# One stage for the adjacency part, the router and the shared experts, and the context's rotation moved among the routed experts

## The chip, the cores and the metric

The kernel runs on one core of a Trainium2 chip. The metric is the device time of one execution in microseconds (us); less is better. Of the kernel before there are three timed executions and one that was recorded by the profiler.

## The reference

The input is x, 4 batches of 512 tokens with 512 numbers each, and a context of 4 x 512 tokens with 128 numbers each. Four blocks follow on each other, each with a residual. "ln" is a layer norm over the 512 numbers.

```python
# block 1: a learned adjacency of the context, blended with ln(x) as the raw one
sim = (ctx @ Wq.T) . (ctx @ Wk.T)          # 512 x 512 for each batch, scaled
A = sigmoid(sim) * (sim >= the 153rd largest of its row)
A = (A + A.T) / 2
x = x + (1 - g) * ln(x) + g * A
# block 2: experts on h = ln(x)
x = x + sum over the best 2 of 8 routed experts (352 inner units each, weighted)
      + shared(h)        # silu(h @ sw1.T) * (h @ sw3.T) @ sw2.T, 704 inner units
# block 3: latent attention, 16 heads; keys and values come from the context,
# rotated by position: ctx * cos + rotate_half(ctx) * sin
x = x + attention(ln(x), ctx)
# block 4: a gated network with 2048 inner units
x = x + ffn(ln(x))
```

## The kernel before

The program is a row of stages, each a block of its own: inside one the five engines run their own queues and meet at semaphores, and between two all engines wait for each other. In the big matmuls every operand is split into two fp16 halves, a high one (a copy made by ScalarE) and a low one (the difference, made by VectorE), and a product is three fp16 matmuls (`split_matmuls`, lines 149 to 156).

- `stage_adjacency` (line 204): blocks 1 and the norm ahead of block 2, batch after batch. For a batch TensorE makes the projections and four tiles of similarities in fp32 (`similarities`, L650 and L655), ScalarE copies them out, VectorE searches the 153rd largest value of each row: four probes and a recount, each of four counting instructions (L510, L542) and a dozen tiny ones, then the largest eight of what is left (L552, L554) and a pick (L556 to L565). It masks (L606), scales x (L618), adds A (L622) and, after TensorE's transposes (L699), A transposed (L627); statistics (L94, and of the next batch L484, L487), normed rows (L120), the low halves of the transposed rows (L133). The order on each engine is written out by hand, one loop turn per batch. Beside it runs a preparation for block 3, four heads per batch: TensorE folds a head's weights (L673, L677, L680), ScalarE copies out (L448 to L460), POOL makes the low halves (L393 to L395), SP loads each head (L299 to L304) and stores pairs (L334 to L337). POOL also rotates the context, two pieces per batch (L401 to L406), and SP stores them. SP writes zeros over the experts' input rows (L342).
- `stage_router` (line 720): VectorE picks two experts for each token and computes each row's place in a list sorted by expert; ScalarE writes all normed rows anew (L780).
- `stage_ffn` with tag f0 (line 1120): the shared experts in two groups of 352 inner units, padded to 384. For each group and batch, three pieces of 128 inner units: 12 matmuls for the gate and 12 for the up part; silu on ScalarE (L1205), and on VectorE the product (L1254), the high half (L1262) and the low half (L1264); then 36 matmuls down and four additions to x (L1239). Weights are split on the way in (L1174, L1178). POOL meanwhile scatters all rows to the experts' input by 32 indirect DMAs (L1819).
- `stage_experts` (line 885): 39 tiles of 128 rows, each with the weights of one expert. POOL splits the weights of experts 1 to 7 (L973, L974, L976) in the first part of the stage and has nothing after that.
- `stage_combine`, `stage_attention` and `stage_ffn` with tag f1 are blocks 3 and 4.

Of the kernel before, what the change touches and what calls it, by code (L numbers as in the profile page):

```python
# [11 lines left out]
P = 128  # L12
# [3 lines left out]
C = 128  # L16
# [187 lines left out]
def stage_adjacency(nc, keep, d, scratch, gate_w, mv1, rstd1, s8):  # L204
    with ExitStack() as ctx:
        sc = Scope(nc, ctx)
        ctxT = sc.sb("ctxT", [P, B, S])
        wq, wk = sc.sb("wq0", [P, P]), sc.sb("wk0", [P, P])
        gam = sc.sb("gam", [P, 8])
        GR, GS, OMG, HG = (gam[:, i:i + 1] for i in range(4))  # L210
        gate_raw = sc.sb("gate_raw", [P, KD, E])
        gate32 = sc.sb("gate32", [P, KD, E])
        QT, KT = sc.sb("QT", [P, S]), sc.sb("KT", [P, S])
        sim = sc.sb("sim", [P, 2, NT, S])
        A = sc.sb("A", [P, NT, S])
        hit = sc.sb("hit", [P, NT, S], mybir.dt.uint8)
        rest = sc.sb("rest", [P, NT, D])
        xn = [rest[:, i, :] for i in range(NT)]
        lo_t = sc.sb("lo_t", [P, NT])
        step = sc.sb("step", [P, NT])  # L220
        probe = sc.sb("probe", [P, NT])
        cnt = sc.sb("cnt", [P, NT])
        top = sc.sb("top", [P, NT])
        st1 = sc.sb("st1", [P, NT, 6])
        mvs = sc.sb("mvs", [P, NT, 2])
        sds = sc.sb("sds", [P, NT])

# [6 lines left out]
        ones = sc.sb("ones", [P, 1])  # L234
        fa, fb = sc.sb("fa", [P, NT]), sc.sb("fb", [P, NT])
        st0 = sc.sb("st0", [P, NT, 6])
        mv0 = sc.sb("mv0", [P, NT, 2])
        std0, rstd0 = sc.sb("std0", [P, NT]), sc.sb("rstd0", [P, NT])

        r_wq = [sc.sb(f"r_wq{i}", [P, D]) for i in range(2)]  # L240
        r_kcq = [sc.sb(f"r_kcq{i}", [P, Q3, P]) for i in range(2)]
        r_qr = [sc.sb(f"r_qr{i}", [P, Q3, R]) for i in range(2)]
        r_kckv = [sc.sb(f"r_kckv{i}", [P, C]) for i in range(2)]
        r_wo = [sc.sb(f"r_wo{i}", [P, D]) for i in range(2)]
        r_kr = [sc.sb(f"r_kr{i}", [P, R]) for i in range(2)]
        wc = sc.sb("wc", [P, R])
        st_q = [sc.sb(f"st_q{i}", [P, KD, 2, 2, R], FP16) for i in range(2)]
        st_v = [sc.sb(f"st_v{i}", [P, 2, 2, D], FP16) for i in range(2)]
# [4 lines left out]

        cos = sc.sb("cos", [P, S])
        sin = sc.sb("sin", [P, S])
        craw, crot = sc.sb("craw", [P, S]), sc.sb("crot", [P, S])
        rope = craw

        ps_proj = sc.ps("ps_proj")
# [1657 lines left out]
```

## Time and profile before

| what | us |
|---|---|
| median of the three timed executions | 1987.84 (1987.56 to 1992.77) |
| the profiled execution's own time | 1992.16 |
| its span in the trace, from the first to the last instruction | 1990.5 |

The views are the page of the profile (shares over the whole span), windows (busy time of each engine in a stretch), the timeline (instructions in order, each with start, length, engine, line, operation, and in brackets the idle time ahead of it and what ended it) and the view of one line. Times in the timeline and in windows count from the span's start. PE is TensorE, PEld its weight loads, DVE is VectorE, ACT is ScalarE, POOL is GpSimd, SP issues DMAs. PEclk is the granted clock of TensorE as a share of 2.4 GHz: 0.5 is 1.2 GHz and 1.0 is 2.4 GHz, and a value between is a mean over both. The rows are in the section after the next.

### The profile page before, as it was taken

The page shows a single profiled execution, that of the slowest core. Times are in us where ns is not written, and L with a number is a line of the kernel's source. Part 1 is how long each engine was busy: PE and PEld are TensorE (multiplying, and loading weights), DVE is VectorE, ACT ScalarE, POOL GpSimd, SP SyncE. Part 2 cuts the span into 40 slices and gives each one's busy share as a digit, 9 for nine tenths or more (in the row PEclk, how much of TensorE's full clock was granted, in tenths as well). Part 3 has the DMA queues.
Part 4 walks back from the last instruction along what each step waited for, and adds up shares of the span by engine and source line. Part 5 has one row for each costly group of instructions (what it writes and reads, how often), then busy time and mean ns, then how long its engine had stood idle before and what let it go on. Part 6 is the DMA issues. An engine that isn't in the chain of part 4 may idle for free. (4 is left out here: it accounts for less than half of the span.)

```text
span 1990.5 us, 29469 instructions
## 1 busy us (share of the span) xinstructions
PE 1727.4 (87%) x10324; PEld 863.7 (43%) x10325; DVE 1135.2 (57%) x2382; ACT 692.0 (35%) x1422; POOL 476.8 (24%) x530
## 2 busy tenths in 40 slices
PE   6355429998899993599999999999969999999999
PEld 3233314443566661244444444444435444444444
DVE  6889873433222223587888888777756334333332
ACT  3233341101223331466666666666623111111100
POOL 2234336000777301332432332222200000000000
PEclk7666659999999996899999999999989999999999
DMA  7346236000545324300000000000030000100001
GB/s 244 116 161 203 86 144 243 1 1 32 175 165 173 116 79 140 135 12 1 28 17 1 22 22 1 1 1 1 2 127 22 22 22 22 43 1 1 1 27 59
DMA packets 68245, 132.81 MB, mean 67 GB/s; under 512 B 14880, under 2 KB 25376, under 8 KB 66592
## 3 DMA queue, kind: packets, MB, share of 16 engines
q1 hardware_dynamic: 54960, 86.93, 12.8%
q0 software_dynamic: 9456, 36.97, 5.5%
q10 hardware_dynamic: 3712, 7.34, 1.0%
q8 instruction: 74, 1.21, 0.2%
q14 instruction: 43, 0.35, 0.1%
HBM read 89.01 MB, written 42.21 MB: 66 GB/s over the span
## 5 line engine op out<-in xcount | busy, mean ns | idle before, releaser
L1502 POOL TENSOR_SCALAR p<-p,rinv 128x512 f32<-128x512 f32 x256 | 185.1, 736 | 434.0 <-DVE rinv L1715 434.0
L1205 ACT ACTIVATE f_silu<-f_psG 128x512 f32<-128x512 f32 x88 | 52.5, 597 | 553.5 <-PE f_psU L155 553.5
L1254 DVE SCALAR_TENSOR_TENSOR f_silu<-f_psU,f_silu 128x512 f32<-128x512 f32 x88 | 60.8, 691 | 311.0 <-ACT f_silu L1205 311.0
L1645 ACT ACTIVATE p<-psS,nmx 128x512 f32<-128x512 f32 x256 | 173.7, 683 | 137.2 <-DVE nmx L1719 137.1
L1724 DVE TENSOR_TENSOR pT<-psT,pT 128x512 f16<-128x512 f32 x256 | 174.6, 683 | 49.5 <-ACT pT L1638 49.4
L1638 ACT ACTIVATE pT<-psT 128x512 f16<-128x512 f32 x256 | 138.9, 594 | 82.3 <-PE psT L1545 79.8
L1719 DVE TENSOR_REDUCE nmx<-psS 128x1 f32<-128x512 f32 x256 | 163.7, 680 | 3.7 <-PE psS L1531 1.8
L153 PE MATMUL f_psD<-f_w,f_hT 128*128 128x512 f16 x352 | 133.4, 379 | 0.0
L154 PE MATMUL f_psD<-f_w,f_hT 128*128 128x512 f16 x352 | 133.4, 379 | 0.0
L155 PE MATMUL f_psD<-f_w,f_hT 128*128 128x512 f16 x352 | 133.4, 379 | 0.0
L1239 DVE SCALAR_TENSOR_TENSOR x<-f_psD,x 128x512 f32<-128x512 f32 x96 | 65.1, 688 | 97.3 <-PE f_psD L155 97.3
L1518 PE MATMUL psQK<-xT_later,wqc 128*128 128x512 f16 x384 | 96.5, 389 | 15.5 <-DVE K L1700 15.5
L1531 PE MATMUL psS<-K,Q 64*128 64x512 f16 x768 | 106.6, 383 | 1.0 <-ACT p L1645 1.0
L1545 PE MATMUL psT<-ident,p 64*128 64x64 f32 x2048 | 91.9, 230 | 16.4 <-DVE pT L1724 16.3
L153 PE MATMUL f_psG<-xT_later,f_w 128*128 128x512 f16 x256 | 98.0, 383 | 8.6 <-DVE xT_later L133 8.6
L1545 PEld LDWEIGHTS psT<-ident,p 64*128 64x128 f32 x2048 | 75.1, 139 | 68.2 <-issue 59.8
L1568 PE MATMUL psO<-wvo,cx 128*128 128x512 f16 x256 | 97.1, 379 | 1.9 <-DVE cx L1706 1.9
L153 PE MATMUL psC<-pT,kvs 128*128 128x512 f16 x256 | 98.6, 385 | 0.0
L154 PE MATMUL f_psG<-xT_later,f_w 128*128 128x512 f16 x256 | 98.0, 383 | 0.0
L155 PE MATMUL f_psG<-xT_later,f_w 128*128 128x512 f16 x256 | 98.0, 383 | 0.0
L154 PE MATMUL psC<-pT,kvs 128*128 128x512 f16 x256 | 97.6, 381 | 0.0
L155 PE MATMUL psC<-pT,kvs 128*128 128x512 f16 x256 | 97.5, 381 | 0.0
(295 smaller groups left out, 3639.7 us busy)
## 6 DMA issues: line engine op xcount, KB each, us to landing
e_raw<-in_w_e POOLq DMA_DIRECT2D x19, 768.0 KB, 4.7
f_raw<-in_w SPq DMA_DIRECT2D x12, 1024.0 KB, 4.8
expert_inputs<-zeros SPq DMA_DIRECT2D x8, 1280.0 KB, 8.3
e_x<-expert_inputs SPq DMA_DIRECT2D x39, 256.0 KB, 2.7
expert_outputs<-e_y SPq DMA_DIRECT2D x39, 256.0 KB, 2.0
f_raw<-in_w_s SPq DMA_DIRECT2D x6, 768.0 KB, 6.3
x<-in_x SPq DMA_DIRECT2D x4, 1024.0 KB, 9.3
r_wq<-in_wq SPq DMA_DIRECT2D x16, 256.0 KB, 2.7
```

Source lines behind the costliest of these rows:

```text
L153: nc.tensor.matmul(out, lhs(0), rhs(0), start=i == 0, stop=False)
L154: nc.tensor.matmul(out, lhs(0), rhs(1), start=False, stop=False)
L155: last = nc.tensor.matmul(out, lhs(1), rhs(0), start=False, stop=i == n - 1)
L1502: nc.gpsimd.tensor_scalar(p32[n % 2][h][:, :], p32[n % 2][h][:, :], rinv[:, n % 2, h:h + 1], 1.0, ALU.mult, ALU.mult).then_inc(s_norm, 1)
L1518: last = nc.tensor.matmul(psQK[:, :], *all_mm[i], start=i == 0, stop=i == len(all_mm) - 1)
L1531: last = nc.tensor.matmul(psS[h][:, :], Q[p % 2][rows, i, t * P:(t + 1) * P], K[p % 2][rows, j, :], start=(i, j) == (0, 0), stop=(i, j) == ...
L1545: last = nc.tensor.transpose(psT[part][:, (h * NT + l) * R:(h * NT + l + 1) * R], p32[n % 2][h][rows, l * P:(l + 1) * P], keep.ident[rows, ...
L1568: nc.tensor.matmul(psO[t % 2][:, :], cs(0), ws(0), start=k == 0, stop=False)
L1638: nc.scalar.activation(half_of(n, part, 0), turned_half(part), ACT.Copy).then_inc(s_thi, 1)
L1645: nc.scalar.activation(p32[i][h][:, :], psS[h][:, :], ACT.Exp, bias=nmx[:, i, h:h + 1], accum_out=rsum[:, i, h:h + 1]).then_inc(s_exp, 1)
L1719: nc.vector.tensor_reduce(nmx[:, n % 2, h:h + 1], psS[h][:, :], AX.X, ALU.max, negate=True).then_inc(s_max, 1)
L1724: nc.vector.tensor_tensor(half_of(n, part, 1), turned_half(part), half_of(n, part, 0), ALU.subtract).then_inc(s_tlo, 1)
```

## The change

`stage_adjacency`, `stage_router` and the first `stage_ffn` become one stage, `stage_first`. For batches b = 0 to 3 each engine's queue holds the adjacency work of batch b with the shared experts' work of batch f = b - 1 put between, by hand; the shared experts of the last batch run after the loop, beside the router. In detail:

- The shared experts' weights (`SharedWeights`) lie in SBUF as a whole, 704 inner units without padding: five pieces of 128, and a sixth piece of 64 whose gate and up columns stand side by side in one set of 128 (`mixed`), so that one set of 12 matmuls makes both. A batch has 6 sets for the gates, 5 for the up parts and 4 x 17 matmuls down. The weights come in six pieces, loaded by POOL, high halves by ScalarE and low halves by VectorE, all during batch 0.
- The gates have one PSUM bank (`psG`), the up parts two, the way down two, which the projections and similarities use too.
- ScalarE takes over the hidden units' high halves, the scaling of x and the normed rows. All low halves of the hidden units are VectorE's, and the low halves of the folded weights go from POOL to VectorE.
- The buffers of the preparation (raw weights, staging) are single instead of double.
- The router's count and place computation stands behind the loop; VectorE puts `hidden(f, 0)` in its middle and the rest of the last batch behind it. POOL scatters the rows when the places are there, and the stage ends when they have landed.
- The rotation goes to the experts' stage: POOL does it there after its last weights, with the weights' raw tiles as buffers.

The search, the router's arithmetic, the experts' tiles and blocks 3 and 4 are as before.

```diff
+def stage_first(nc, keep, d, scratch, e_raw, s_eraw):
...
+            def store_pair(pair):
+                sp.wait_ge(s_plo, 2 * pair + 2)
...
+            def prepared(h):
+                e = h % 2
+                a.wait_ge(s_vps, h + 1)
+                a.wait_ge(s_pps, h + 1)
+                a.wait_ge(s_rk, 16 * (h + 1))
+                if e == 0:
+                    upto(a, s_wst, 48 * (h // 2))
...
+            def hidden_low(f, p):
+                if f < 0:
+                    return
+                v.wait_ge(s_hhi, 6 * f + p + 1)
...
+                    nc.vector.tensor_tensor(hT[:, j, 1, :], sg[p % 3][:, :], hT[:, j, 0, :], ALU.subtract).then_inc(s_mlo, 1)
...
+            for b in range(B):
+                f, h = b - 1, 4 * b
+                probed(b, 0)
+                if b == 0:
+                    low_piece(0)
+                probed(b, 1)
+                if b == 0:
+                    low_piece(1)
+                hidden(f, 0)
+                folded_low(h)
+                probed(b, 2)
+                hidden(f, 1)
+                hidden_low(f, 0)
...
+                probed(b, 3)
+                hidden(f, 2)
+                hidden_low(f, 1)
+                folded_low(h + 1)
...
+                recounted(b)
+                eights(b, (0, 1))
+                hidden(f, 3)
+                hidden_low(f, 2)
...
+                eights(b, (2, 3))
+                folded_low(h + 2)
+                picked(b)
+                hidden(f, 4)
+                hidden_low(f, 3)
+                masked(b)
+                folded_low(h + 3)
...
+                hidden(f, 5)
+                hidden_low(f, 4)
...
+                    if n == 1:
+                        hidden_low(f, 5)
+                take(f, 0)
...
+            def folded(h):
+                pe.wait_ge(s_ra, 64 * (h + 1))
+                upto(pe, s_plo, h)
...
+            def gate(f, p):
...
+                upto(pe, s_silu, 6 * f + p)
+                if p == MIX + 1:
+                    pe.wait_ge(s_h32, 6 * f + p)
...
+            def up(f, p):
...
+                if n >= 2:
+                    pe.wait_ge(s_h32, 6 * ((n - 2) // 5) + place_of((n - 2) % 5) + 1)
...
+            for b in range(B):
+                f, h, more = b - 1, 4 * b, b + 1 < B
+                scores(f)
+                gate(f, 0)
+                folded(h)
+                up(f, 0)
+                folded_query(h)
+                if more:
+                    projected(b + 1, 0)
+                    projected(b + 1, 1)
+                gate(f, 1)
+                gate(f, 2)
+                folded(h + 1)
+                up(f, 2)
+                folded_query(h + 1)
...
+                gate(f, 4)
+                folded_query(h + 2)
+                up(f, 4)
+                folded(h + 3)
+                gate(f, 5)
+                folded_query(h + 3)
+                up(f, 5)
+                turned(b, 0)
+                turned(b, 1)
+                down(f, 0)
+                turned(b, 2)
+                turned(b, 3)
+                down(f, 1)
+                down(f, 2)
+                normed(b, 0)
+                normed(b, 1)
+                down(f, 3)
+                normed(b, 2)
+                normed(b, 3)
...
-def stage_experts(nc, keep, scratch, w13, w2, raw, s_raw):
+def stage_experts(nc, keep, d, scratch, raw, s_raw):
...
+            pool.wait_ge(s_ready, 3 * E)
+            rope_tables(0)
+            rope_in(0)
+            rope_in(1)
+            for n in range(2 * B):
+                q, st = n % 2, st_c[n % 2]
+                pool.wait_ge(s_tab, 32 * (n // B + 1))
+                pool.wait_ge(s_rin[q], 32 * (n // 2 + 1))
+                nc.gpsimd.tensor_tensor(same[q], same[q], cos, ALU.mult)
+                nc.gpsimd.tensor_tensor(turned[q], turned[q], sin, ALU.mult)
+                pool.drain()
+                nc.gpsimd.tensor_tensor(same[q], same[q], turned[q], ALU.add).then_inc(s_rot, 1)
...
+                nc.gpsimd.tensor_copy(st[:, 0, :], same[q])
+                pool.drain()
+                nc.gpsimd.tensor_tensor(st[:, 1, :], same[q], st[:, 0, :], ALU.subtract).then_inc(s_rot, 1)
+                pool.wait_ge(s_rot, 2 * n + 2)
+                pool.dma_start(scratch.kvs[n, :, :], st[:, :, :].rearrange("p l n -> p (l n)")).then_inc(s_cst[q], 16)
+                if n + 2 < 2 * B:
+                    rope_in(n + 2)
```

## Rows read from the trace of the kernel before

**Rows 1.** The page, 40 slices of the span: TensorE's granted clock in tenths.

```profile
PEclk7666659999999996899999999999989999999999
```

**Rows 2.** Windows: engines' busy us, clock, DMA: third batch, router, shared experts, routed experts.

```profile
core 0: us, PE busy (x) PEld busy (x) DVE busy (x) ACT busy (x) POOL busy (x), PEclk, DMA share, GB/s
148.00:213.00 65.00, 32.31 (x111) 20.96 (x110) 58.30 (x167) 21.11 (x46) 24.00 (x27) 0.63 0.47 155
278.00:295.00 17.00, 1.20 (x4) 0.93 (x4) 12.68 (x94) 13.03 (x19) 0.98 (x5) 0.50 0.36 139
295.00:490.00 195.00, 189.27 (x864) 85.08 (x864) 74.76 (x110) 23.92 (x31) 33.79 (x32) 0.97 0.17 64
490.00:761.00 271.00, 251.91 (x1560) 159.37 (x1560) 70.34 (x120) 80.06 (x159) 131.64 (x84) 0.97 0.42 140
```

**Rows 3.** The timeline of VectorE, third batch: start us, us, line, what, idle before.

```profile
161.34 0.75 DVE L510 TENSOR_SCALAR_CACHE_REDUCE hit<-sim,cur 128x512 uint8 x1
...
166.62 0.75 DVE L510 TENSOR_SCALAR_CACHE_REDUCE hit<-sim,cur 128x512 uint8 x1
...
183.88 4.97 DVE L606 SCALAR_TENSOR_TENSOR A<-sim,lo_t,A 128x512 f32<-128x512 f32 x4 [1.01 <-issue]
...
190.63 2.83 DVE L618 TENSOR_SCALAR x<-x,fa,fb  x4 [0.20 <-issue]
...
202.24 2.44 DVE L484 BATCH_NORM_STATS2 st<-x 128x6 f32 x4
...
207.12 1.91 DVE L120 TENSOR_SCALAR rest<-x,ln_meanvar,ln_rstd 128x512 f32 x4
```

**Rows 4.** Two lines of VectorE over the run: duration ns min/median/max.

```profile
L606 DVE SCALAR_TENSOR_TENSOR A<-sim,lo_t,A x16: 739/1018/1747, 56.6 to 255.6; 128x512 f32<-128x512 f32 x16
...
L526 DVE TENSOR_TENSOR nxt<-cur,off x4: 164/1146/1211, 24.6 to 219.7; 128x4 f32<-128x4 f32 x4
```

**Rows 5.** The timeline of VectorE in the shared experts' stage.

```profile
318.96 0.69 DVE L1254 SCALAR_TENSOR_TENSOR f_silu<-f_psU,f_silu 128x512 f32<-128x512 f32 x1 [3.21 <-ACT f_silu L1205]
...
320.24 0.69 DVE L1264 TENSOR_TENSOR f_hT<-f_silu,f_hT 128x512 f16<-128x512 f32 x1
...
336.39 1.75 DVE L1178 SCALAR_TENSOR_TENSOR f_w<-f_raw,f_w 128x1536 f16<-128x1536 f32 x1
```

**Rows 6.** The timeline of TensorE, matmuls of the adjacency stage while the clock was full.

```profile
126.67 1.04 PE L699 MATMUL ps_T<-ident,A 128*128 128x128 f32 x8
...
176.46 0.88 PE L673 MATMUL ps_wc<-r_qr,r_kcq 128*128 128x64 f32 x6 [0.39 <-DMA r_kr<-in_wkr]
177.18 1.08 PE L677 MATMUL ps_vo<-r_wo,r_kckv 128*128 128x512 f32 x2
178.43 1.10 PE L680 MATMUL ps_wq<-wc,r_wq 128*128 128x64 f32 x8 [0.18 <-ACT wc L448]
```

**Rows 7.** Where the router ends (VectorE's timeline) and the scatter runs (POOL's).

```profile
292.55 0.18 DVE L862 CAST place_in_experts<-placef 128x32 uint32<-128x32 f32 x1
...
295.73 1.11 POOL L1819 DMA_INDIRECT expert_inputs<-xn_rows,place_in_experts  x1 [16.22 <-POOLq L722]
...
337.62 1.36 POOL L1819 DMA_INDIRECT expert_inputs<-xn_rows,place_in_experts  x1 [0.30 <-issue]
```

**Rows 8.** Windows in the experts' stage, POOL with weights and without.

```profile
618.00:670.00 52.00, 51.00 (x324) 32.58 (x323) 13.44 (x24) 15.55 (x32) 41.46 (x26) 1.00 0.50 170
670.00:722.00 52.00, 52.00 (x331) 33.41 (x330) 14.43 (x26) 16.29 (x34) 0.61 (x1) 1.00 0.24 81
```

**Rows 9.** POOL's timeline, one rotation of the context in the adjacency stage.

```profile
218.35 1.26 POOL L401 TENSOR_TENSOR craw<-craw,cos 128x512 f32<-128x512 f32 x1 [2.59 <-DMA crot<-in_ctx_rot]
...
221.15 1.26 POOL L404 TENSOR_TENSOR craw<-craw,crot 128x512 f32<-128x512 f32 x1 [0.32 <-issue]
223.15 1.15 POOL L406 TENSOR_TENSOR st_c<-craw,st_c 128x512 f16<-128x512 f32 x1 [0.74 <-ACT st_c L432]
```

**Rows 10.** Windows in the attention stage, TensorE with gaps.

```profile
850.00:870.00 20.00, 16.78 (x140) 7.26 (x138) 16.46 (x34) 12.39 (x29) 7.44 (x11) 0.91 0.07 24
```

More of the change, by code:

```diff
@@ new lines, in stage_first @@
+        late = Scope(nc, ctx)
+        m8 = late.sb("sorted8", [P, T, E])
+        i8 = late.sb("index8", [P, T, E], U32)
+        if8 = late.sb("index8f", [P, T, 2])
+        hot = late.sb("hot", [P, 2, T, E])
+        both = late.sb("both", [P, T, E])
+        cum = [late.sb(f"cum{i}", [P, T, E]) for i in range(2)]
+        total = late.sb("total", [P, T, E])
+        fill = late.sb("fill", [P, E, T])
+        nt = late.sb("nt", [P, E])
+        end = [late.sb(f"end{i}", [P, E]) for i in range(2)]
@@ L412, in _ @@
+            pool.wait_ge(s_zst, 16 * E)
+            pool.wait_ge(s_place, 1)
+            for t in range(T):
+                for c in range(2):
+                    nc.gpsimd.indirect_dma_start(scratch.xs[:, :], bass.IndirectOffsetOnAxis(keep.place[:, c, t:t + 1], 0),
+                                                 rows[:, t, :], None).then_inc(s_rows, 16)
+            pool.wait_ge(s_rows, 32 * T)
         @block.scalar
         def _(a):
+            pieces = list(sw.pieces())
+            LOADS = [4, 4, 4, 4, 2, 5]
@@ L466, in batch @@
                 if more:
                     deviations(b + 1)
[L468 removed]
+                for n in range(NT):
+                    high(b, n)
                 if more:
[L470 to L479 removed]
@@ L593, in _, with recounted, eights @@
-        @block.vector
-        def _(v):
+            def recounted(b):
+                counts(b % 2)
+                nc.vector.tensor_scalar(off[:, :], cur[:, 1, :], TARGET - 4.0, None, ALU.is_lt)
+                v.drain()
+                nc.vector.scalar_tensor_tensor(off[:, :], cur[:, 1, :], TARGET + 4.0, off[:, :], ALU.is_gt, ALU.add,
+                                               accum_out=bad[:, 0:1])
+                v.drain()
+                v.nop().then_inc(s_bad, 1)
+            def eights(b, tiles):
+                for n in tiles:
+                    nc.vector.scalar_tensor_tensor(rest[:, n % 2, :], hit[:, n, :], -FAR, sim[:, b % 2, n, :], ALU.mult, ALU.add)
+                    v.drain()
+                    nc.vector.max(eight[:, n, :], rest[:, n % 2, :])
@@ L624, in batch @@
+                    nc.vector.scalar_tensor_tensor(xs, rows[:, 4 * b + n, :], HG, xs, ALU.mult, ALU.add)
+                hidden(f, 5)
+                hidden_low(f, 4)
                 v.drain()
```

1102 lines of the change are left out of this document (648 added, 454 removed).

## The prediction

> **What bounds the kernel now.** I read the stages first, as windows, then the timeline of the bounding engine in each. The adjacency part ends at 278 us, the router at 295, the shared experts at 490, the routed ones at 761; the rest is unchanged code [rows 2]. In the adjacency part VectorE sets the pace: 58.3 of a batch's 65 us are its own, while TensorE has 32.3, most of them at a low clock. In the shared experts' stage TensorE sets it: 189 of 195 us, VectorE 75. In the router's 17 us TensorE has 1.2. So two stages of opposite bounds stand one behind the other, and the clock of TensorE is 0.5 to 0.7 in the first six slices and 0.9 to 1.0 once matmuls are dense [rows 1]. The routed experts are TensorE's (252 of 271 us).
>
> **VectorE's sum for a batch after.** It starts at 65.0 us. The scaling of x (2.8) and the normed rows (1.9) go to ScalarE [rows 3], 0.3 of copies go. POOL's tensor work leaves the stage, and beside it VectorE's instructions now stretch: the mask takes 1.24 us each in the third batch where the fastest takes 0.74, which is 2.0 for four, and a 4-element operation 1.15 where 0.16 is possible [rows 3, 4]. With other tiny ones I put 6.5 us of stretch in a batch (3.0 from these rows, 3.5 my estimate). Some 1.5 us of waits go too. That leaves 52. The Trainium skill (GPSIMD Engine Reference, Specifications) says that POOL shares VectorE's SBUF interfaces and disturbs it where an instruction has two SBUF inputs or a two-port mode; by that rule the mask is hit and an instruction that reads PSUM is not. The trace agrees as far as the mask goes.
> Added are 16 instructions of the kind that takes 0.69 us, 0.65 from start to start [rows 5]: 6 products, 6 low halves, 4 additions: 10.4. That VectorE makes all six low halves is 3.9 of it. The folded weights' low halves, four heads of 256, 512 and 64 elements, appear nowhere on VectorE; bounds are 0.7 (the 512 alone) and 2.1 for a head (three times the full one), and I take 1.2, so 4.8. Sum: 52 + 15 = 67 us.
>
> **TensorE's sum.** The old stage's 864 matmuls in 189 us give 0.216 each at the full clock. A batch has 132 + 68 = 200 of them: 43 us. The rest at the full clock [rows 6]: folding 0.9 + 1.1 + 1.1 = 3.1 for a head, 12.3 for four; two projections and four similarities at 1.08 each, 6.5; 8 tiles of transposes at 0.52, 4.2; scores 1.3. Together 67 us, as much as VectorE. At half the clock it would be 134.
>
> **How the two mesh.** Neither can run ahead: one bank for the gates, two for the up parts, one set of folding buffers. I followed one batch through the written order with these durations, from the start of the first probe. The probes stand 5.3 us apart [rows 3], about 5.0 without the stretch. VectorE's waits: about 1 us at folded_low(h), whose input ScalarE copies only when the queries are folded; TensorE's third gate waits for hidden(1), behind the third probe (at 18.5 us), and so up 2 ends at 26 and VectorE waits 1.3 at hidden(2), 1.1 at the next folded_low, 0.6 at hidden(3); 3.3 at folded_low(h+2), and 1.6 more there, because ScalarE's `prepared` waits for the store of the pair before, which SP issues only behind four loads; 2 at the transposes of A, where down(0) waits for the last low half and turned(2) stands behind down(0); 3 at the end, where transposes and highs alternate over two banks. That is 14 us: 81. For some fifteen handovers between engines, which I had at 0.1 us and which the trace shows at 0.1 to 0.3 (0.39 ahead of a folding, [rows 6]), I add 3, and 2 for a clock that falls once or twice in a batch. **86 us for batches 1 and 2.** Batch 3 has no next one to prepare: 2.4 for x's statistics [rows 3] and an estimated 3.5 for the similarities' and the factors, so 80.
> The clock's 2 us come from attention, where TensorE with 16.8 busy us of 20 and gaps between held 0.91 [rows 10]; my batch has TensorE 67 of 86 busy.
>
> **Batch 0.** VectorE's first probe starts near 21 us as before. Then 52 + 4.8, and six low pieces of the weights at 1.75 or a little less [rows 5], 10; waits for ScalarE's high pieces, for folding at half the clock and at the end I put at 8. It ends at 96.
>
> **The tail.** After the last low half: scores and their copy 2 us; the router's vector work from 278.3 to 292.7 [rows 2, 7], 14.5; a product and a wait for the counts 2; then POOL's 32 scatters, which run from 295.7 to 339.0 [rows 7], 43.3, and 2.7 to land. That is 64.5. TensorE beside it: three sets, then idle until hidden(1) stands behind the router (at 19), eight sets 21, a handover 2, four tiles down 15: 57. So the scatter, hidden before under 195 us of matmuls, now sets the stage's end; 1 us for the switch.
>
> **The rotation.** After its last weights, near 671, POOL has nothing to do until 761 (0.6 busy us between 670 and 722) [rows 2, 8]. One rotation: products and sum 3.8, low half 1.2 [rows 9]; a copy to fp16, 0.5 to 1.2 by the same rows; drains and three DMA issues 3. Some 8.5 us, eight of them 68, and 6 for the first loads: 74 of 90 us. VectorE in that stage has 13.4 busy us with POOL working and 14.4 without, in equal windows with TensorE full in both [rows 8]: I take nothing for contention, and the cover is 16 us wide.
>
> **Sum.** 96 + 2 x 86 + 80 + 64.5 + 1 = 413.5, where the experts' stage now starts at 490: 76.5 saved against the profiled execution's 1992.2, so 1915.7. The median of the runs shown is 4.3 lower: **1911**, and the range is against the median too.
>
> **Rivals.**
> *VectorE alone bounds.* If loads, stores and matmuls never keep it waiting for more than 5 us, batches take 72, batch 3 66 and batch 0 90: 365, 125 saved, 1863. For it: TensorE's work is just as long and could hide. Against: one gate bank. 0.10.
> *The handshakes bound.* If TensorE's queue loses its order at each of the four `folded` (single raw buffers: loads of 2.7 to 3 us begin only when the matmuls before are done) and the clock sags to 0.75 as a mean, a batch costs 100 and the tail 66: 96 + 200 + 94 + 66 + 1 = 457, 33 saved, 1955. For it: each folding needs a round over ScalarE, VectorE and SP. 0.20.
> *Slower: TensorE stays at half its clock.* Its place is batches 1 to 3. Its waits of 2 to 4 us between sets keep it at 1.2 GHz as in the third batch (0.63 on average with 32 of 65 us busy, [rows 2]), and 134 us of work bound each batch: 96 + 134 + 134 + 121 + about 90 for the last experts + 1 = 576, 86 lost, 2074. It decides from 111 us for a batch on, where nothing is saved. Against it stands that a TensorE which bounds has no gaps, and full slices show 0.9 to 1.0 [rows 1]. The Trainium skill (TensorE: Matmul & The Clock Gate, HAM oscillation) tells of a kernel whose short bursts with waits between fell back to the low clock at each wait; by that rule this rival would be the result. The trace agrees in the adjacency part and speaks against it in attention. 0.05.
> *The rotation doesn't fit.* If each takes 12 us, because its loads are not hidden, 102 us stand in 90 and the experts' stage grows by 12: 1923, inside my range. 0.05.
> *The change doesn't cost VectorE what it says.* If ScalarE's high halves come late (ScalarE has some 35 us per batch with table loads), low halves wait and not the products; up to 5 us a batch, inside the range.
>
> **Numbers.** The forecast has 0.60, the rivals 0.10, 0.20, 0.05 and 0.05. The folded low halves' bounds (-6 to +11 over three batches) lie inside. The range goes from 1872, short of the first rival's 1863, to 1950, short of the second's 1955. Slower by over 0.3% (about 6 us, what a measurement here can tell from none): 0.04, within it 0.02, faster 0.94.
>
> **What the changed profile would show.** The first stage's end, by the start of the first expert copies, at 413; batches spaced 86 us by the mask; in them VectorE busy near 67 and TensorE near full clock; third gates released by VectorE's product; down(0) by the last low half. POOL's scatter from about 366, later than TensorE's end. POOL's last rotation 16 us ahead of the stage's end. I am wrong if the batches lie above 95 or below 76, if TensorE's clock in them is under 0.8, or if attention or the last stage change by more than 2 us.

## The result and the profile after

The changed kernel took 1910.21 us as the median of four executions (1905.57 to 1914.29), the kernel before 1988.07 beside it (1987.56 to 1992.77). The ratio is 0.9603, with a 95% interval of 0.9576 to 0.9629: 77.9 us less. The execution that the profiler recorded was the shortest of the four, 1905.57 us with a span of 1903.8.

TensorE's granted clock over 40 slices, beside [rows 1]: of the first stage only the second slice (5) and the ninth (7, in which the stage ends) are below 8 tenths, where six slices stood at 5 to 7.

```profile
PEclk8589899879999968999999999999989999999999
```

Windows of the changed kernel: the third turn of the loop from mask to mask, the tail of the first stage, the routed experts, attention and the last stage, beside [rows 2].

```profile
core 0: us, PE busy (x) PEld busy (x) DVE busy (x) ACT busy (x) POOL busy (x), PEclk, DMA share, GB/s
148.37:233.44 85.07, 68.48 (x358) 34.95 (x357) 59.70 (x185) 28.85 (x54) 0.00 (x0) 0.92 0.43 141
344.00:409.80 65.80, 46.93 (x241) 21.19 (x237) 23.28 (x109) 9.87 (x17) 32.45 (x36) 0.89 0.33 128
409.80:678.80 269.00, 250.72 (x1560) 158.60 (x1560) 70.32 (x120) 80.06 (x160) 190.92 (x152) 0.97 0.50 168
704.05:1378.80 674.75, 633.57 (x4880) 289.25 (x4880) 519.29 (x1036) 406.32 (x919) 208.14 (x280) 0.98 0.07 21
1378.80:1903.80 525.00, 508.18 (x2368) 234.26 (x2368) 213.83 (x336) 76.65 (x102) 0.00 (x0) 0.98 0.09 33
```

What was 65 us with TensorE busy for 32 us at clock 0.63, and behind it 195 with TensorE full [rows 2], has become turns of 85 with both engines busy: TensorE 68.5 at 0.92, VectorE 59.7. (An engine's busy time here counts overlaps once; its own pace is a little longer.) The routed experts start at 409.8 instead of 490. From there on the lengths are 269.0, 25.3, 674.8 and 525.0, against 271, 26.8, 676.9 and 525.8 in the trace of before: the code is the same but for POOL's rotation, whose 59 us more on POOL stand in the experts' window (190.9 against 131.6 [rows 2]).

The end of each batch is its last low half on VectorE (of the transposed rows). Batch 0 ends so at 91.3; the three rows end batches 1, 2 and 3:

```profile
177.11 1.29 DVE L840 TENSOR_TENSOR xT<-f_psT,xT 128x512 f16<-128x512 f32 x2 [0.37 <-ACT xT L576]
...
262.57 1.29 DVE L840 TENSOR_TENSOR xT<-f_psT,xT 128x512 f16<-128x512 f32 x2 [0.38 <-ACT xT L576]
...
342.21 1.29 DVE L840 TENSOR_TENSOR xT<-f_psT,xT 128x512 f16<-128x512 f32 x2 [0.38 <-ACT xT L576]
```

| part of the first stage | predicted | measured |
|---|---|---|
| batch 0 ends | 96 | 91.3 |
| batch 1, batch 2 | 86, 86 | 87.1, 85.5 |
| batch 3 | 80 | 79.6 |
| tail and switch to the next stage | 65.5 | 66.3 |
| routed experts start | 413.5 | 409.8 |

**Where the waits are.** VectorE's waits in the three batches, by what was waited for (us in total, times, longest us), then TensorE's longest and ScalarE's for the staging:

```profile
DVE st_q L698 <- ACT st_k L543: 38.8, 12, 6.4
DVE s_silu L675 <- PE f_psU L155: 12.7, 7, 3.6
PE f_psG L153 <- DVE s_silu L670: 24.6, 3, 9.3
ACT st_q L540 <- DMA wkr_scratch<-st_k: 34.1, 6, 8.0
```

The first line is the new one. VectorE's first low half of a folded head (L698) waits for ScalarE's copy (L540 to L543) for 38.8 us in three batches, 12.9 in each, and ScalarE itself waits at L540 for a DMA out of the staging tile. One such place in the timelines of SyncE, ScalarE, VectorE and TensorE:

```profile
185.67 0.38 SPq L376 DMA_DIRECT2D r_kcq<-in_kcqT  x1
...
187.15 0.43 SPq L379 DMA_DIRECT2D r_wo<-in_woT  x1
187.62 0.43 SPq L391 DMA_DIRECT2D wqc_scratch<-st_q  x1
...
189.45 0.50 SPq L394 DMA_DIRECT2D wkr_scratch<-st_k  x1
...
193.36 0.38 ACT L540 ACTIVATE st_q<-f_psA 128x256 f16<-128x256 f32 x1 [7.65 <-DMA wkr_scratch<-st_k]
...
194.40 0.43 DVE L698 SCALAR_TENSOR_TENSOR st_q<-f_psA,st_q 128x256 f16<-128x256 f32 x1 [5.38 <-ACT st_k L543]
...
200.40 0.69 DVE L670 SCALAR_TENSOR_TENSOR s_silu<-f_psG,s_silu 64x512 f32<-64x512 f32 x1
...
193.05 0.38 PE L155 MATMUL f_psG<-xT,s_mixed 128*128 128x512 f16 x1
201.24 0.59 PE L153 MATMUL f_psG<-xT,s_w 128*128 128x512 f16 x1 [7.82 <-DVE s_silu L670]
```

To be read so: SyncE issues the four loads of the next folded weights at 185.67, when TensorE has done with the buffers, and only then the three stores of the pair of heads before (187.62 to 189.45, L391 to L394). The staging is single, so ScalarE, ready at 185.7 (7.65 us before 193.36), stands at L540 until the last store has landed, at 193.36; VectorE stands until 194.40 (5.38 us); its probe's third part starts that much later, and behind that stands the mixed piece's product (L670, 200.40), for which TensorE's third gate has waited 7.82 us. So the late store costs VectorE, and through VectorE TensorE. The clock falls behind it, as windows of the changed kernel show:

```profile
184.00:192.00 8.00, 8.00 (x40) 4.35 (x39) 4.30 (x22) 1.70 (x3) 0.00 (x0) 1.00 0.59 175
192.00:202.00 10.00, 2.18 (x9) 0.74 (x8) 7.00 (x27) 2.96 (x7) 0.00 (x0) 0.76 0.47 170
202.00:212.00 10.00, 10.00 (x44) 5.21 (x43) 5.89 (x25) 2.83 (x7) 0.00 (x0) 0.90 0.29 75
```

The questions left: whether these two waits are what a batch costs, or whether VectorE's or TensorE's own work would hold it anyway; what POOL's absence is worth; what sets the end of the tail; and how wide the rotation's cover is. **Theory one**, from this trace: the two waits set the batch. **Theory two**, the prediction's: the engines' own sums, 67 us each, and unavoidable handovers set it, so a moved wait turns up elsewhere.

### The profile page after: what moved, and what is told of

Same layout as the page of the kernel before. It is cut to its first block and busy times, and to the rows that moved or that the text cites. A ratio compares the mean times of both kernels' runs of the same rounds, so it can differ in the third digit from the quotient of the medians.

```text
span 1903.8 us, 28904 instructions
## 1 busy us (share of the span) xinstructions
PE 1689.7 (89%) x10260; PEld 836.9 (44%) x10261; DVE 1080.3 (57%) x2353; ACT 695.7 (37%) x1412; POOL 458.9 (24%) x523
## 5 line engine op out<-in xcount | busy, mean ns | idle before, releaser
L1595 ACT ACTIVATE f_silu<-f_psG 128x512 f32<-128x512 f32 x64 | 38.2, 597 | 397.0 <-PE f_psU L155 397.0
L1644 DVE SCALAR_TENSOR_TENSOR f_silu<-f_psU,f_silu 128x512 f32<-128x512 f32 x64 | 44.2, 691 | 217.5 <-ACT f_silu L1595 217.5
L1958 PE MATMUL psO<-wvo,cx 128*128 128x512 f16 x256 | 97.1, 379 | 1.9 <-DVE cx L2096 1.9
L1959 PE MATMUL psO<-wvo,cx 128*128 128x512 f16 x256 | 97.0, 379 | 0.0
L1960 PE MATMUL psO<-wvo,cx 128*128 128x512 f16 x256 | 97.0, 379 | 0.0
L153 PE MATMUL f_psU<-xT_later,f_w 128*128 128x512 f16 x256 | 97.0, 379 | 0.0
L154 PE MATMUL f_psU<-xT_later,f_w 128*128 128x512 f16 x256 | 97.0, 379 | 0.0
```

Source lines behind the costliest of these rows:

```text
L153: nc.tensor.matmul(out, lhs(0), rhs(0), start=i == 0, stop=False)
L154: nc.tensor.matmul(out, lhs(0), rhs(1), start=False, stop=False)
L1958: nc.tensor.matmul(psO[t % 2][:, :], cs(0), ws(0), start=k == 0, stop=False)
L1959: nc.tensor.matmul(psO[t % 2][:, :], cs(0), ws(1), start=False, stop=False)
```

## The experiments

The profiler's execution and the medians of one kernel on different chips differ by some us (a second set of executions of the changed kernel: 1915.14 against 1910.21), so a version is also read by where its routed experts start in its trace. That was 409.8 and 410.6 in the changed kernel's two traces.

Batch 0 ends at different times in different traces, whether an edit touches it or not, so the start of the routed experts mixes its spread with the effect. This table takes the first stage of each trace apart, in us: the end of batch 0, the three batches behind it (each end is that of the last low half on VectorE), and the rest up to the routed experts.

| version | batch 0 ends | batches 1 to 3 | rest |
|---|---|---|---|
| changed kernel, two traces | 91.3, 92.1 | 252.2, 252.3 | 66.3, 66.3 |
| the stores ahead of the loads | 88.9 | 223.2 | 66.6 |
| the second product early | 89.6 | 243.2 | 66.3 |
| the zeros late | 89.0 | 257.1 | 66.2 |
| both moved waits | 91.0 | 211.9 | 66.3 |
| low halves on POOL | 91.8 | 254.9 | 65.9 |
| the same with both moved waits | 88.8 | 211.3 | 66.0 |
| POOL made busy | 89.1 | 269.7 | 66.4 |
| half the scatter | 91.8 | 253.4 | 58.3 |
| a longer rotation | 92.3 | 255.7 | 66.4 |
| the tail, with both moved waits | 88.5 | 214.2 | 63.8 |
| all together | 90.6 | 210.2 | 63.4 |

Batch 0 lies between 88.5 and 92.3, and the three batches of the four traces in which nothing in them was edited between 252.2 and 255.7. Differences of that size show nothing.

**The changed kernel again.**

> The changed kernel, unaltered, on the chip of the three runs beside it: about 1910 us, the base for them.

1915.14 us (1910.72 to 1915.89, five executions), ratio to before 0.9624 (0.9608 to 0.9641). Batches from mask to mask 84.1, 85.2 and 81.8 us, L698 <- L543 38.8 us as in the first trace. Its routed experts took 273.3 us, 4.3 more than in the other trace, with the clock at 0.96 instead of 0.97: that stage varies so much by itself.

**The stores ahead of the loads.**

```diff
-                if h + 1 < H:
-                    load_folded(h + 1)
                 if h % 2 == 0 and h >= 2:
                     store_pair(h // 2 - 1)
+                if h + 1 < H:
+                    load_folded(h + 1)
```

> The store of the pair of heads before is issued on SyncE ahead of the next head's folded weight, where it stood behind it. Theory (ScalarE's scaled copy of every second head waits for that store, and VectorE's low half of the folded head waits for the copy: 12 waits with 38.8 us in three batches): the copies come some 2 to 4 us sooner, of which 1 to 2 per pair reach VectorE, so 8 to 14 us shorter in all (1896 to 1902 us). Rival (the wait only stands in for one on TensorE or on the transfer itself, whose bytes fill the DMA engines): within 2 us of the control.

1880.08 us (1876.04 to 1884.0), ratio 0.9458 (0.9439 to 0.9476): 35 us shorter than the changed kernel beside it, far more than the 8 to 14 expected. The experts start at 378.6, 32.0 us sooner; 3.2 of it is batch 0, and the three batches are 29.1 shorter. From mask to mask they take 75.7, 74.6 and 71.7. SyncE's timeline of this version, around the same stores:

```profile
142.70 0.62 SPq L391 DMA_DIRECT2D wqc_scratch<-st_q  x1
...
143.84 0.54 SPq L394 DMA_DIRECT2D wkr_scratch<-st_k  x1
170.80 0.38 SPq L376 DMA_DIRECT2D r_kcq<-in_kcqT  x1
```

VectorE's wait for the folded head in the three batches, same view as above:

```profile
DVE st_q L698 <- ACT st_k L543: 8.2, 8, 2.3
```

The three stores now go out 27 us ahead of the loads at 170.80; they had been ready all that time behind a load that waited for TensorE. L698's wait falls from 38.8 to 8.2 us (in the whole stage from 40.4 to 9.1), and 29.1 us of the three batches went: nearly one for one. TensorE's wait at the third gate falls with it, from 25.0 to 13.0. The expectation had more than half of the wait come back elsewhere, above all at L675, behind TensorE's up products; in the whole stage L675 waits 29.6 us for them, where it waited 31.4 before.

**The second product early.**

```diff
                 folded_low(h)
-                probed(b, 2)
                 hidden(f, 1)
+                probed(b, 2)
                 hidden_low(f, 0)
```

> VectorE makes the second hidden product ahead of the probes' third part, where it made it behind them. Theory (TensorE's third gate waits 6 to 9 us for that product in each of three batches, and its clock falls behind the wait): the wait falls to 3 to 5 us, 2 to 4 us a batch, 8 to 12 us in all (1898 to 1902 us). Rival (VectorE is the engine that sets the batch, and the product has to wait for ScalarE's sigmoid product there, so the wait moves from TensorE to VectorE): within 2 us of the control.

1897.34 us (1894.18 to 1905.45), ratio 0.9553 (0.953 to 0.9577), 17.8 shorter; the experts start 11.5 us sooner (399.1), of which 2.5 are batch 0 and 9.0 the three batches. TensorE's wait at the third gate falls from 25.0 to 14.7 us in the three batches, 10.3 less, and L698's stays (39.3). The three batches moved as expected (8 to 12); the other 6 us of the median lie behind the stage, 2.7 of them in the routed experts.

**The zeros late.**

```diff
-                if h >= 6 and h < 6 + E:
-                    store_zeros(h - 6)
...
+            for n in range(E):
+                store_zeros(n)
             store_pair(H // 2 - 1)
```

> The eight stores of zeros (1280 KB each) are issued behind the last head instead of beside heads 6 to 13. Theory (they share the DMA engines with the store and loads that ScalarE and TensorE wait for): 2 to 8 us shorter (1902 to 1908 us). Rival (the folded weights' loads fill the DMA engines with or without them, and the last batch's stores and the scatter now collide with the zeros instead): 0 to 10 us longer.

1913.34 us (1909.26 to 1920.52), ratio 0.9634 (0.9611 to 0.9657), the same as the control, where 2 to 8 us less were expected; the experts start 1.7 us later. The three batches take 257.1, 1.4 more than the longest of the unedited ones: without the zeros they are no shorter. ScalarE's waits for the store are 32.9 us against 34.0. So the store was late because of its place in the queue, not because 1280 KB of zeros stood beside it.

**Both moved waits together.**

> Both moves together: the stores ahead of the folded loads (35 us shorter alone) and the second hidden product ahead of the third probe (18 us shorter alone). Theory (two waits at different places of a batch, so they add): 1858 to 1866 us. Rival (VectorE without its wait for the store is held by TensorE's up products instead, and the early product has part of the same time): 1868 to 1880 us.

1867.59 us (1866.53 to 1871.48), ratio 0.9402 (0.9389 to 0.9415). The experts start at 369.2, 41.4 us sooner than in the control. The three batches are 40.4 shorter, where the parts alone gave 29.1 and 9.0, together 38.1: they add. The time lies between the 1858 to 1866 expected and the rival's 1868. From mask to mask the batches take 71.8, 70.9 and 69.7 us. A window from mask to mask:

```profile
135.52:206.44 70.92, 63.69 (x358) 33.85 (x357) 59.42 (x185) 28.98 (x54) 0.00 (x0) 1.00 0.52 169
```

The largest waits of TensorE and of VectorE from 135 to 207 us (us, times, longest); of the 3.3 one wait of 1.7 lies ahead of the mask, in the turn before:

```profile
PE f_psA L153 <- DVE xT L840: 1.6, 1, 1.6
PE f_psG L153 <- DVE s_silu L670: 1.5, 1, 1.5
DVE s_silu L675 <- issue: 3.3, 2, 1.7
DVE s_silu L670 <- ACT s_silu L551: 2.4, 1, 2.4
```

The batch is as long as in the first rival's case, VectorE without its waits at 72 us a batch. TensorE's clock is 1.00, in the next turn 0.98, where it was 0.92, with its long gaps gone, and its own work at the full clock is seen: 63.7 us. VectorE's named waits in the turn are 7.5 us, so its own work is 63.4, as long as TensorE's. Theory one holds: the two waits went, and little turned up elsewhere. (The median fell by 47.5 us against the control; the 6 beyond the stage are no more than the later stages vary by themselves.)

**Low halves back on POOL.** POOL makes the low halves of the five full pieces of hidden units in the first three batches of the shared experts, VectorE no longer (15 of its 24); the pieces' readers wait for POOL's semaphore.

```diff
+            for f in range(B - 1):
+                for p in range(6):
+                    if p != MIX:
+                        pool.wait_ge(s_hhi, 6 * f + p + 1)
+                        nc.gpsimd.tensor_tensor(hT[:, full(p), 1, :], sg[p % 3][:, :], hT[:, full(p), 0, :],
+                                                ALU.subtract).then_inc(s_plw, 1)
```

> The low halves of the five full pieces of hidden units go to POOL for the first three batches of the shared experts; the mixed piece and the last batch stay VectorE's. VectorE gives up 15 instructions of 0.65 us, 9.8 us in all. Theory (VectorE's own work sets the batch, as the prediction's sum has it): 6 to 10 us shorter than the control. Rival (the batch is set by waits around the store and the third gate, and VectorE only waits longer): within 3 us. Third (POOL's instructions of 1.2 us come later than VectorE's and stretch VectorE's mask): 3 to 10 us longer.

1912.12 us (1907.51 to 1912.57), ratio 0.9613 (0.96 to 0.9626). The experts start at 412.6, 2.0 later than in the control. VectorE's waits in the three batches:

```profile
DVE st_q L710 <- ACT st_k L555: 46.5, 12, 7.7
```

46.5 where it was 38.8 (the line is L698 of the changed kernel): VectorE's busy time from the first batch's mask to the fourth's fell by 7.2 us (169.5 against 176.7), and 7.7 us became a longer wait at the same place. In the changed kernel "all low halves by VectorE" costs nothing.

> The two moved waits and the low halves on POOL together. With the waits in place the low halves on POOL gave 3 us of 9.8. Theory (with the waits gone VectorE's own work is nearer to what sets the batch, so more of the 9.8 us shows): 5 to 9 us shorter than the two moves alone (1859 to 1863 us). Rival (TensorE's third gate and up products set it then): within 2 us of them. Third (POOL's halves come later, down(0) waits for the last of them): longer.

With the two waits moved as well: 1866.97 us (1865.3 to 1874.66), ratio 0.9402 (0.9381 to 0.9422), the same as without POOL's help. Batches 71.7, 71.1 and 69.0 against 71.8, 70.9 and 69.7. No batch got shorter by more than 0.7, and the expectation of 5 to 9 us failed. VectorE gained less than it gave up, though: its busy time from the first mask to the fourth fell by 4.0 us (172.3 against 176.3), where thirteen instructions of 0.68 had gone, 8.9. Beside POOL others got longer, as the low half of 64 elements (305 instead of 215 ns) and one operation on 4 elements in the recount (807 instead of 170). So 4.0 us less on VectorE brought 0.6 in three batches; which engine sets the batch of 71 is not shown by it. TensorE is busy 65.2 of 71.1 us, its own waits are of 1.4 to 1.6 us, VectorE's of up to 2.7.

**POOL made busy.** After batch 0's transposed rows POOL makes 100 additions of the zeros tile to itself into a tile that nobody reads.

```diff
+            pool.wait_ge(s_lo, NT)
+            for _ in range(100):
+                nc.gpsimd.tensor_tensor(noise[:, :], zeros[:, :], zeros[:, :], ALU.add)
+                pool.drain()
             pool.wait_ge(s_lo, T)
```

> POOL, idle in this stage, adds 100 additions of two SBUF tiles (128x512 fp32) into a tile of its own, from the end of batch 0 through most of batch 2; nobody waits for them. It measures what POOL's work costs beside this stage, the term of 6.5 us a batch in the prediction (the rotation and low halves that left). Theory of the prediction: the mask back at 1.0 to 1.7 us each and tiny operations at 1.1, 8 to 13 us longer in all. Rival (only the mask stretches): 2 to 4 us longer. Rival (stretch is hidden by the waits): 0 to 1.

1928.34 us (1920.99 to 1929.79), ratio 0.9696 (0.9683 to 0.971), 13.2 longer than the control; the experts start 14.5 later, and the three batches take 17.4 more, above the 8 to 13 expected. Groups of VectorE by shape in this version, over the 125 us in which POOL was busy (busy us, mean ns):

```profile
L760 DVE COPY_PREDICATED low<-above,cur 128x8 f32<-128x8 uint32 x7 | 6.8, 968 | 0.5
L840 DVE SCALAR_TENSOR_TENSOR A_then_rows<-sim,lo_t,A_then_rows 128x512 f32<-128x512 f32 x4 | 5.9, 1523 | 0.0
L896 DVE SCALAR_TENSOR_TENSOR x<-A_then_rows,gam,x 128x512 f32<-128x512 f32 x4 | 5.8, 1506 | 0.1
L693 DVE TENSOR_TENSOR s_hT<-s_silu,s_hT 128x512 f16<-128x512 f32 x5 | 4.9, 988 | 0.0
L903 DVE SCALAR_TENSOR_TENSOR x<-f_psT,gam,x 128x512 f32<-128x512 f32 x4 | 2.9, 748 | 2.7 <-PE f_psT L1075 2.5
L743 DVE TENSOR_SCALAR_CACHE_REDUCE hit<-sim,cur 128x512 uint8<-128x512 f32 x32 | 21.9, 738 | 0.2
L756 DVE TENSOR_SCALAR above<-cur 128x4 uint32<-128x4 f32 x7 | 4.3, 607 | 0.5
L761 DVE COPY_PREDICATED high<-below,cur 128x8 f32<-128x8 uint32 x7 | 1.1, 157 | 0.0
```

The same forms in the control:

```profile
L755 DVE COPY_PREDICATED low<-above,cur 128x8 f32<-128x8 uint32 x8 | 1.4, 171 | 0.6
L835 DVE SCALAR_TENSOR_TENSOR A_then_rows<-sim,lo_t,A_then_rows 128x512 f32<-128x512 f32 x4 | 2.7, 744 | 0.0
L891 DVE SCALAR_TENSOR_TENSOR x<-A_then_rows,gam,x 128x512 f32<-128x512 f32 x4 | 2.7, 748 | 0.1
L688 DVE TENSOR_TENSOR s_hT<-s_silu,s_hT 128x512 f16<-128x512 f32 x6 | 4.1, 679 | 0.0
L898 DVE SCALAR_TENSOR_TENSOR x<-f_psT,gam,x 128x512 f32<-128x512 f32 x4 | 2.8, 746 | 1.5 <-PE f_psT L1070 1.4
L738 DVE TENSOR_SCALAR_CACHE_REDUCE hit<-sim,cur 128x512 uint8<-128x512 f32 x38 | 26.1, 741 | 0.2
```

The mask (L840 here, L835 there) goes from 744 to 1523 ns, the additions of A from 748 to 1506, low halves from 679 to 988, a copy of eight elements from 171 to 968. The addition that reads PSUM (748, 746) and the count with one tile as input (738, 741) are untouched. The instructions on 4 and 8 elements don't divide so: above<-cur has one tile as input and goes from 170 to 607, while high<-below,cur with two, directly behind low<-above,cur, stays at 157 (164 in the control).

The Trainium skill (GPSIMD Engine Reference, Specifications) has the two engines share SBUF interfaces, with contention for VectorE's instructions with two SBUF inputs or in a two-port mode. These rows agree for 128x512 elements, where each form with two SBUF inputs got longer and the others did not.

VectorE's busy time in the first two turns is 35.3 us longer than in the control (75.9 and 76.5 against 57.4 and 59.7), while the three batches took 17.4 more, and L698's wait fell from 40.4 to 24.7 in the whole stage: half of what VectorE lost was hidden in waits.

**Half the scatter.** Rows go to their first expert only; the second expert's rows are left out.

> Leaves out the scatter of the rows to their second expert: 16 indirect DMAs instead of 32. Theory (behind the scatter TensorE's last product stands only some 6 us ahead of the stage's end): the scatter ends 21 us sooner, the stage 5 to 9 us. Rival (the scatter alone sets the end, TensorE's work had been waiting for something of it): about 20 us shorter.

1906.77 us (1902.25 to 1908.37), ratio 0.9588 (0.9572 to 0.9604). The timeline of the changed kernel, the last scatter of 32 and the start of the experts:

```profile
403.94 0.97 POOL L489 DMA_INDIRECT expert_inputs<-A_then_rows,place_in_experts  x1 [0.30 <-issue]
...
409.80 2.64 ACT L1377 ACTIVATE e_w<-e_raw 128x1408 f16<-128x1408 f32 x2 [21.74 <-PEq L260]
```

That of this version, VectorE's last addition and the start:

```profile
402.53 0.69 DVE L709 SCALAR_TENSOR_TENSOR x<-f_psD,x 128x512 f32<-128x512 f32 x1 [2.98 <-PE f_psD L1140]
...
403.52 2.64 ACT L1377 ACTIVATE e_w<-e_raw 128x1408 f16<-128x1408 f32 x2 [14.24 <-PEq L260]
```

The last low half of this version's last batch, and its last scatter:

```profile
343.97 1.29 DVE L840 TENSOR_TENSOR xT<-f_psT,xT 128x512 f16<-128x512 f32 x2 [0.37 <-ACT xT L576]
...
385.18 0.97 POOL L489 DMA_INDIRECT expert_inputs<-A_then_rows,place_in_experts  x1 [0.30 <-issue]
```

The batches ended 1.8 us later here, so both are counted from the last low half. With sixteen DMAs less the last scatter starts 20.5 us sooner (39.9 behind it, not 60.4), but the stage ends only 8.0 sooner (58.3, not 66.3): TensorE's last product and the addition behind it are then last. In the changed kernel the scatter sets the end, with 8 us to the next bound.

**A longer rotation.**

```diff
-                nc.gpsimd.tensor_tensor(st[:, 1, :], same[q], st[:, 0, :], ALU.subtract).then_inc(s_rot, 1)
+                nc.gpsimd.tensor_tensor(st[:, 1, :], same[q], st[:, 0, :], ALU.subtract)
+                pool.drain()
+                nc.gpsimd.tensor_copy(st[:, 0, :], same[q])
+                pool.drain()
+                nc.gpsimd.tensor_tensor(st[:, 1, :], same[q], st[:, 0, :], ALU.subtract).then_inc(s_rot, 1)
```

> On the changed kernel: each of the eight rotations makes its cast and its low half twice, 2.1 us more with the drains, 17 us on POOL in all, in the experts' stage. In the changed kernel's trace POOL's last rotation ends 8 us ahead of that stage's end. Theory (the rotation is free up to that cover and then one for one): the experts' stage 8 to 10 us longer, nothing elsewhere, 1922 to 1925 us. Rival (the cover is the 16 us of the prediction): 0 to 2 us. Rival (POOL's work also slows VectorE or the DMA in that stage): over 12 us.

1919.69 us (1918.68 to 1923.76), ratio 0.9661 (0.9645 to 0.9678). POOL's last store and its first instruction of the next stage in the changed kernel's timeline:

```profile
670.03 0.60 POOL L1365 DMA_DIRECT2D kvs_scratch<-st_c  x1 [0.29 <-POOL st_c L1363]
679.52 1.04 POOL L1775 DMA_INDIRECT y<-expert_outputs,place_in_experts  x1 [8.89 <-POOLq L1234]
```

The same two in this version:

```profile
687.52 0.60 POOL L1369 DMA_DIRECT2D kvs_scratch<-st_c  x1 [0.29 <-POOL st_c L1367]
691.23 1.04 POOL L1779 DMA_INDIRECT y<-expert_outputs,place_in_experts  x1 [3.11 <-POOLq L1234]
```

POOL's idle time ahead of the next stage was 8.9 us (15.4 in the changed kernel's second trace) and is 3.1 here, which is the landing of the store: now the rotation sets the end of the experts' stage. That stage takes 276.1 us, against 269.0 and 273.3. Of the 15.4 us added (eight times 1.9), 3 to 7 show, less than the 8 to 10 expected; less the 3.1 for the landing the cover had been 5.8 and 12.3 us in the two traces. One for one beyond it would be 9.6 or 3.1 us; the stage grew by 7.1 or 2.8. The two traces leave no closer test.

**The tail.** On top of the two moved waits: the gates' normalization behind the places, and TensorE's count ahead of the last batch's second gate.

```diff
+            pe.wait_ge(s_iota, 1)
...
+            nc.tensor.matmul(psA[:, T * E:2 * T * E], ones[:, :], chosen, start=True, stop=True).then_inc(s_cnt, 1)
             gate(f, 1)
-            pe.wait_ge(s_iota, 1)
...
```

> The two moved waits, and in the tail: the gates' normalization (1.9 us) behind the places, and TensorE's count of the choices ahead of the second gate of shared experts, where VectorE waited 2.2 us for it. Theory (router, then scatter, set the end of the stage): the scatter starts 3.5 to 4 us sooner and so does the stage's end, 1863 to 1865 us. Rival (TensorE's last product, 6 us ahead of the end, gets later as the gates wait behind the count): 0 to 2 us.

1865.2 us (1863.46 to 1869.9), ratio 0.9379 (0.9365 to 0.9393). From the last low half to the first scatter 17.5 us instead of 20.2: 2.7 of the 3.5 to 4, as VectorE now waits 1.26 for a silu in the router's middle. From the last low half to the experts it takes 63.8 us instead of 66.3, so 2.5 of it reach the stage's end.

**All together**, POOL's low halves too.

> Everything that helped together: stores ahead of the folded loads, the second hidden product early, the count ahead of the second gate and the gates' normalization behind the places, and the full pieces' low halves of the first three batches on POOL. Theory (the first stage's end moves by the sum of its parts, as the traces had it: 3.2 us for the low halves with the waits moved, 2.7 for the tail): first stage ends 5 to 6 us ahead of the version with only the two moved waits, near 363 us, and the time is 1860 to 1864 us. Rival (the experts' stage takes it back, whose length has varied between 267 and 273 us without any edit to it): 1865 to 1868 us, with the first stage's end at 363 all the same.

1864.43 us (1862.04 to 1866.51), ratio 0.9379 (0.9364 to 0.9393), with the experts' start at 364.3, 4.9 us sooner than with the two moved waits alone; 2.9 of it are the tail's, 1.7 the three batches', which is inside their spread. It, the version with the tail and the two moved waits alone lie within 3.2 us, which such runs hardly tell apart; each is 43 to 46 us faster than the changed kernel's 1910.2 and 120 or more faster than before.

## Why the prediction was right, and where its steps missed

**The total** (1911, measured 1910.2) and the timetable of the first stage came out within 5 us at each point. The reason for the gain, two stages with opposite bounds laid over each other, holds: 490.2 became 409.8, and the rest moved by 6 us between two profiled executions of which one was slow for its kernel (1992.16 against a median of 1988.07) and one the shortest of its four. Inside the sum several steps were off and balanced, so that it came so near is in part luck.

- **VectorE's own sum**, predicted 67. From mask to mask the third turn takes 85.1, and the named waits in it are 21.6: 63.5 are its own. The stretch that left with POOL was 8.6 in the third batch instead of 6.5 (the mask 2.2, the other 6.4 in seven forms of 4 elements, measured against their durations after); the folded low halves are 1.1 a head (0.34, 0.60 and 0.13 from start to start) where I took 1.2. The last 1 us of the difference isn't taken apart. VectorE's busy time, which I expected near 67 too, is 59.7. The mask is at 745 ns for all 16.
- **The waits**, predicted 14 and 3 for handovers and 2 for the clock, 19: measured 21.6 in the third turn, 24.5 and 18.2 in the ones beside it. This is where the story failed, though the size didn't. The step was the store: "1.6 more there, because ScalarE's `prepared` waits for the store of the pair before, which SP issues only behind four loads". It had the right mechanism at one of its two places in a batch and about a sixth of the price: VectorE waited 12.9 us a batch at folded_low, of which 7.0 were predicted for all reasons, and with the stores out from behind the loads this wait fell by 30.6 us in three batches and the batches by 29.1, 9.7 for each. The other miss is the third gate: "up 2 ends at 26 and VectorE waits 1.3 at hidden(2)"; the gate waited 7.5 to 9.3 us and hidden(2)'s wait was 3.1, and moving one product gave 9.0 in three batches.
- **What bounds a batch.** Neither sum, but the two waits. With them gone a batch takes 71, the first rival's 72; that rival had 0.10 because "one gate bank" spoke against it. The bank was no hindrance. It was right about what a batch could be, not about the kernel as it was written. Its 5 us of waits were 7.5 and VectorE's own work 63.4 instead of 67; and that VectorE alone bounds is not shown, as TensorE's work is as long there (63.7) and 4.0 us less on VectorE brought 0.6.
- **TensorE's sum**, 67 at the full clock: 63.7 busy and 1.00, where its waits are gone. In the changed kernel the clock was 0.92 in the third turn, worth more than my 2 us: 68.5 busy less 63.7 is 4.8. By windows of that trace it fell three times: to 0.58 from 181 to 184 us, behind gaps of 1.5 and 1.6; to 0.62 from 196 to 205, in and behind the gap of 7.8; to 0.72 from 229 to 235, around the one of 3.6. Gaps of 1.5 and 1.6 stand in the turn with both waits moved too, at 1.00, so a gap of that length does not explain the first fall alone. The rival with half the clock didn't come. The Trainium skill (TensorE: Matmul & The Clock Gate, HAM oscillation) has the clock fall at each wait between short bursts; the trace agrees with the falls at the long waits (0.76 around the gap of 7.8 us), but from 205 to 226 us, with TensorE busy throughout, it was back at 1.00.
- **Batch 0**: 91.3 where I had 96, and 88.5 to 92.3 over all traces. The runs didn't take apart which of its terms was too long.
- **The tail**: 66.3 against 65.5. The first scatter came 20.2 behind the last low half instead of 18.5 (the wait for TensorE's counts alone is 2.2, where 2 stood for it and a product), the 32 took 41.2 instead of 43.3, and landing and switch 4.9 instead of 3.7: here too errors balanced. TensorE ended at 401, 58 behind the last low half, as predicted, and the scatter was last, which half the scatter showed.
- **The rotation**: free, as predicted, but 9.3 us from store to store instead of 8.5, and with a cover of 6 to 12 us, not 16. VectorE's busy time in that stage is 70.3 us before and after, so "nothing for contention" held. From the end of POOL's last weights (591.0) to its last store (670.0) it took 79 us, not 74, and the landing of that store, 3.1, was not in the sum.
- **What would have made it wrong**: batches above 95 or below 76, a clock under 0.8, changes of over 2 us later on. The batches took 87.1 and 85.5 at a clock of 0.90 and 0.92. Attention is 2.1 us shorter, just over that bound. From the first of attention's products with the context (psC) to the last stage's first gate it is 643.8 us in the trace of before, 642.2 in the changed kernel's first trace and 644.8 in its second: this is the spread of one kernel, and the bound was too tight for a single trace.

Still open: the 7 us between the batch of 71 and TensorE's 63.7, which are handovers of 1 to 2 us that no run removed; why batch 0 varies by 4 us; and why the routed experts take 267 to 273 us without an edit to them.

## What to carry to other kernels

An engine's queue of DMAs is a chain too: a store that is ready stands behind a load that waits for another engine, and where staging is single the producer stands behind both. For each single buffer write down who frees it and what stands ahead of that instruction on its queue; here the order of two statements was worth 29 us of three batches (35 by the medians), beside the 78 that the whole change had won. When two engines' sums match, look for the waits that hold both, for work taken off one of them (VectorE, here) can become only a longer wait; and a total that comes out right says little about its terms.

## What the runs showed of the hardware

- VectorE beside a POOL that adds SBUF tiles without pause: forms of 128x512 elements with two SBUF tiles as inputs take up to twice as long (744 to 1523, 748 to 1506, 679 to 988 ns); those that read PSUM, or only one tile, do not (746 and 748, 741 and 738). Among instructions on 4 and 8 elements one with two tiles takes five times as long (171 to 968) and the one behind it does not (164 and 157), and one with a single tile takes three times as long and more (170 to 607).
- 1280 KB stores of zeros beside the loads and stores that others waited for cost nothing that could be measured, though without them the DMA share from 148 to 233 us is 0.26 instead of 0.44.
- TensorE's clock was 0.92 as a mean in a turn with gaps of 7.8 and 3.6 us and three of 1.3 to 1.6, and 1.00 in the same work with no gap over 1.6.
